# Attention with a fused addition and row maximum, and whole-tensor maxima by a transposed column

**Profiler page.** How to read it: one execution, slowest core, us unless ns; L and a number is a source line. 1 busy time by engine, 2 the same in 40 slices (tenths; PEclk the granted TensorE clock), 3 DMA queues, 4 the chain that set the end, 5 groups by cost and what they waited for, 6 DMA issues and landing times. The chain is left out here.

```text
span 936.4 us, 14776 instructions
## 1 busy us (share of the span) xinstructions
PE 779.8 (83%) x5192; PEld 598.6 (64%) x5200; DVE 691.3 (74%) x1100; ACT 551.1 (59%) x867; POOL 149.8 (16%) x124
## 2 busy tenths in 40 slices
PE   4859999998389999999995583899998956983998
PEld 4738888886268887788983242566666633441998
DVE  1828999998577667676654974787888656994897
ACT  2659998876254455544444462355555534876993
POOL 2710000000202222022207940000000003230000
PEclk9969999999679999999996887699999996997899
DMA  9950000000200000000007398266655000000112
GB/s 239 234 69 1 1 1 1 1 1 0 86 16 1 1 0 0 0 0 0 0 1 183 92 190 215 37 127 122 111 103 104 4 6 0 1 0 0 40 58 83
DMA packets 48614, 49.88 MB, mean 53 GB/s; under 512 B 15961, under 2 KB 44633, under 8 KB 46905
## 3 DMA queue, kind: packets, MB, share of 16 engines
q1 hardware_dynamic: 48561, 49.18, 23.9%
HBM read 33.37 MB, written 15.40 MB: 52 GB/s over the span
## 5 line engine op out<-in xcount | busy, mean ns | idle before, releaser
L892 PE MATMUL c_ps_h<-c_xk,c_wk 128*128 128x512 f32 x384 | 98.8, 408 | 18.7 <-DVE c_xk L831 9.7
L892 PEld LDWEIGHTS c_ps_h<-c_xk,c_wk 128*128 128x128 f32 x384 | 70.9, 193 | 44.4 <-DVE c_square L857 20.0
L1285 DVE TENSOR_REDUCE a_top<-a_ps_s 128x4 f32<-128x480 f32 x128 | 78.1, 650 | 27.9 <-PE a_ps_s L1367 27.0
L900 PE MATMUL c_ps_o<-c_wv,c_squares 128*128 128x256 f32 x768 | 94.2, 284 | 0.0
L1266 ACT ACTIVATE a_probs<-a_ps_p 120x512 f32<-120x512 f32 x128 | 70.1, 590 | 40.7 <-PE a_ps_p L1381 40.5
L900 PEld LDWEIGHTS c_ps_o<-c_wv,c_squares 128*128 128x128 f32 x768 | 92.7, 192 | 0.1
L1713 PE MATMUL o_ps<-w_out,o_hi 128*128 128x256 f32 x256 | 63.9, 290 | 15.8 <-DVE o_lo L1681 15.7
L1367 PE MATMUL a_ps_s<-k_pack,q_pack 97*128 97x120 bf16 x512 | 52.7, 232 | 26.6 <-DVE a_top L1285 14.2
L784 ACT ACTIVATE c_square<-c_ps_h 128x512 f32<-128x512 f32 x64 | 38.3, 598 | 61.7 <-PE c_ps_h L892 58.9
L1367 PEld LDWEIGHTS a_ps_s<-k_pack,q_pack 97*128 97x128 bf16 x512 | 35.7, 104 | 49.6 <-DVE a_top L1285 23.7
L1713 PE MATMUL o_ps<-w_out,o_lo 128*128 128x256 f32 x256 | 62.9, 286 | 0.0
(11 more groups left out here) (263 smaller groups left out, 1836.9 us busy)
## 6 DMA issues: line engine op xcount, KB each, us to landing
q_parts<-p_q_parts SPq DMA_DIRECT2D x24, 256.0 KB, 5.4
q_pack<-q_parts SPq DMA_DIRECT2D x16, 384.0 KB, 5.3
xs<-in_x SPq DMA_DIRECT2D x4, 1024.0 KB, 13.1
q_pack<-q_parts SPq DMA_DIRECT2D x16, 256.0 KB, 6.1
out<-xs SPq DMA_DIRECT2D x16, 256.0 KB, 2.2
k_parts<-k_parts_all SPq DMA_DIRECT2D x12, 240.0 KB, 8.1
k_pack<-k_parts SPq DMA_DIRECT2D x16, 180.0 KB, 5.6
q_pack<-q_parts SPq DMA_DIRECT2D x16, 128.0 KB, 6.3
```

The lines of the kernel that those rows point to most:

```text
L892: last = pe.matmul(ps_h[h % 2][:], w_k[w_part][:, k, h * P:(h + 1) * P], k_parts[x_part][:, k, :], start=(n == 0 and k == 0), stop=(n == l ...
L900: last = pe.matmul(banks[j // 2][:, (j % 2) * C:(j % 2 + 1) * C], acts[:, k, j * P:(j + 1) * P], weight[:, k, :], start=(n == 0 and k == 0 ...
L1285: dve.tensor_reduce(top[:, tile, quad * 4:quad * 4 + 4], ps_s[n % 2][:, 0:4 * S2].rearrange("p (h s) -> p h s", h=4), AX.X, ALU.max, negat ...
```

**Old kernel.**

| | before |
|---|---|
| median of 3 runs | 937.15 us (936.16 to 938.2) |
| profiled execution | 938.23 us, span 936.4 us |
| busy PE / DVE / ACT / POOL | 779.8 / 691.3 / 551.1 / 149.8 us |
| L1285 maxima of scores, 128x480 | x128, 650 ns each, 78.1 us |
| L1312 `heads`, tensor_tensor 128x256 | 416 ns each |
| L1653 high part on ScalarE, 128x512 | two in 1.32 us |
| L1713 output products | 512 products; idle before them 15.8 us, 15.7 of it on `o_lo` |

**Reference program.**

```python
x = x + rwkv(layernorm(x))
x = x + xattn(ctx, layernorm(x), mask)      # 16 heads of 16, softmax, output @ Wo.T
xn = layernorm(x)                           # needs mean and variance of each row of x
def quantize_a16(x):
    amax = jnp.clip(jnp.max(jnp.abs(x)), 1e-08, None)     # one maximum over the whole tensor
    scale = 32767.0 / amax
    return jnp.clip(jnp.round(x * scale), -32768.0, 32767.0) / scale
hidden = gelu(quantize_a16(xn) @ W_in_q + b_in)           # 4096 x 1024
x = x + quantize_a16(hidden) @ W_out_q + b_out
```

**Modification.** In attention, `residual` becomes two `tensor_tensor_reduce`, one a row tile of 256 channels, which add and give the row maximum together; the `bn_stats` move behind the third maximum of the scores, the row minimum behind the seventh. In the hidden and the output pass the reduction over partitions moves from GpSimd to TensorE and VectorE: the column is transposed, broadcast over 128 columns, so that each partition of a PSUM bank holds all 128 values, and VectorE reduces them. In the output pass the first group is rounded in four pieces (1, 1, 2 and 4 chunks), with the high parts in between, instead of two pieces of 4.

```diff
 def residual(b):
-    two = bass.ds(b * TILES, TILES)
     wait(dve, s["wo"], b)
-    dve.tensor_tensor(xs[:, two, :], xs[:, two, :], ps_m[:], ALU.add).then_inc(s["x"], 1)
     for t in range(TILES):
         one = bass.ds(b * TILES + t, 1)
-        wait(dve, s["x"], b)
-        dve.bn_stats(stats[:, one, :], xs[:, one, :])
-    dve.tensor_reduce(x_max[:, two], xs[:, two, :], AX.X, ALU.max)
-    dve.tensor_reduce(x_min[:, two], xs[:, two, :], AX.X, ALU.min)
+        dve.tensor_tensor_reduce(xs[:, one, :], xs[:, one, :], ps_m[:, t:t + 1, :], 1.0, NEG_HUGE, ALU.add, ALU.max,
+                                 x_max[:, one]).then_inc(s["x"], 1)
+def smallest(b):
+    two = bass.ds(b * TILES, TILES)
+    wait(dve, s["x"], b, TILES, TILES - 1)
+    dve.tensor_reduce(x_min[:, two], xs[:, two, :], AX.X, ALU.min)
+def moments(b):
+    for t in range(TILES):
+        one = bass.ds(b * TILES + t, 1)
+        wait(dve, s["x"], b, TILES, t)
         dve.bn_stats(stats[:, one, :], xs[:, one, :])
...
 # step(b, i), after maxima(b + 2, n):
+if n == 2 and within(b - 2, B):
+    moments(b - 2)
 if n == 3 and within(b - 1, B):
     normalise(b - 1, 1 - i, 1)
+if n == 6 and within(b - 2, B):
+    smallest(b - 2)
...
 # after the last step:
 residual(B - 2)
 normalise(B - 1, (B - 1) % 2, 1)
-residual(B - 1)
+for b in (B - 2, B - 1):
+    if b == B - 1:
+        residual(b)
+    moments(b)
+    smallest(b)
...
-def largest_of_all(pool, column, ready, everywhere, done):
-    pool.wait_ge(ready, 1)
-    pool.partition_all_reduce(everywhere, column, P, bass.bass_isa.ReduceOp.max).then_inc(done, 1)
+def column_in_all_rows(pe, column, ident, bank, ready, done):
+    pe.wait_ge(ready, 1)
+    pe.transpose(bank[:, 0:P], column.to_broadcast([P, P]), ident[:]).then_inc(done, 1)
...
 # hidden pass and output pass, VectorE (bank: ps_h[0], ps_all):
 dve.wait_ge(s["everywhere"], 1)
+chain.link(dve.tensor_reduce(all_largest[:], bank[:, 0:P], AX.X, ALU.max))
 chain.link(dve.tensor_scalar(all_largest[:], all_largest[:], 1e-8, None, ALU.max))
...
+PIECES_OF_FIRST = ((0, 1), (1, 2), (2, 4), (4, 8))
+FIRST_ROUNDED_AT = (0, 1, 2, 3)
...
-def rounded(g, half):
-    some = (half * HALF_HC, (half + 1) * HALF_HC)
+def rounded(g, n):
+    some = PIECES_OF_FIRST[n] if g == 0 else (n * HALF_HC, (n + 1) * HALF_HC)
     act.activation(levels(g, *some), part(g, *some), ACT.Copy, scale=h_scale[:, 0:1]).then_inc(s["q"], 1)
 def step(g, i):
     for h in range(ON_SCALAR):
-        wait(act, s["q"], g, 2, h // HALF_HC)
+        if g == 0 and h in FIRST_ROUNDED_AT:
+            rounded(0, FIRST_ROUNDED_AT.index(h))
+        wait_rounded(act, g, h)
         wait(act, s["used"], g, HC, h, back=1)
         act.activation(hi[:, h, :], levels(g, h, h + 1), ACT.Copy, scale=out_back[:, h:h + 1]).then_inc(s["hi"], 1)
-        if h == 1 and within(g + 1):
+        if h == (4 if g == 0 else 1) and within(g + 1):
             rounded(g + 1, 0)
-        if h == 4 and within(g + 1):
+        if h == (5 if g == 0 else 4) and within(g + 1):
             rounded(g + 1, 1)
-rounded(0, 0)
-rounded(0, 1)
...
 # output pass, VectorE: the high parts of chunks 6 and 7
-if h == 1:
-    wait(dve, s["q"], g, 2, 1)
+if h == (3 if isinstance(g, int) and g == 0 else 1):
+    wait_rounded(dve, g, HC - 1)
```

More of the change, by code:

```diff
@@ L1402, in output @@
                     wait(pe, s["heads"], b, OCTETS, OCTETS - 1)
-                    wait(pe, s["x"], b, back=1)
+                    wait(pe, s["x"], b, TILES, TILES - 1, back=1)
                     for t in range(TILES):
@@ L1480, in _ @@
             def _(pool):
-                largest_of_all(pool, one_largest[:], s["column"], all_largest[:], s["everywhere"])
                 pool.wait_ge(s["bias"], 16)
-                pool.wait_ge(s["everywhere"], 1)
+                pool.wait_ge(s["ready"], 1)
                 def add_bias(g, i):
@@ L1526, in _ @@
                 dve.wait_ge(s["everywhere"], 1)
+                chain.link(dve.tensor_reduce(all_largest[:], ps_h[0][:, 0:P], AX.X, ALU.max))
                 chain.link(dve.tensor_scalar(all_largest[:], all_largest[:], 1e-8, None, ALU.max))
@@ L1591, in step @@
                         last.then_inc(s["hid"], 1)
+                column_in_all_rows(pe, one_largest[:], ident, ps_h[0], s["column"], s["everywhere"])
                 transposes(0, 0)
@@ L1604, in output_pass @@
         chain = shared["chain"]
-        xs, hidden, h_largest, w_out, out_back = (shared[n] for n in ("xs", "hidden", "h_largest", "w_out", "out_back"))
+        xs, hidden, h_largest, w_out, out_back, ident = (
+            shared[n] for n in ("xs", "hidden", "h_largest", "w_out", "out_back", "ident"))
+        ps_all = m.ps("o_ps_all")
         one_largest, all_largest, h_scale, h_back = (m.sb(f"o_{n}", [P, 1]) for n in ("one", "all", "scale", "hback"))
@@ L1622, in two, with wait_rounded @@
             return xs[:, bass.ds(g * GT + 2 * k, 2), :]
+        def wait_rounded(eng, g, h):
+            if isinstance(g, int) and g == 0:
+                eng.wait_ge(s["q"], [h < z for a, z in PIECES_OF_FIRST].index(True) + 1)
+            else:
+                eng.wait_ge(s["q"], (g - 1) * 2 + len(PIECES_OF_FIRST) + h // HALF_HC + 1)
         with nc.Block() as block:
@@ L1635, in _ @@
                 sp.wait_ge(s["stored"], 16 * 2 * G)
-            @block.gpsimd
-            def _(pool):
-                largest_of_all(pool, one_largest[:], s["column"], all_largest[:], s["everywhere"])
             @block.scalar
@@ L1668, in _ @@
                 dve.wait_ge(s["everywhere"], 1)
+                chain.link(dve.tensor_reduce(all_largest[:], ps_all[:, 0:P], AX.X, ALU.max))
                 chain.link(dve.tensor_scalar(all_largest[:], all_largest[:], 1e-8, None, ALU.max))
@@ L1705, in _ @@
             def _(pe):
+                column_in_all_rows(pe, one_largest[:], ident, ps_all, s["column"], s["everywhere"])
                 def step(g, i):
```

**Outcome.** The edit saved 1.1% of the run time.

The changed kernel took 927.12 us (median of 4 runs, 926.1 to 927.61) beside 937.67 us for the kernel before (median of 4, 936.16 to 941.21) on the same chip: a ratio of 0.9886, 95% interval 0.9867 to 0.9905, or 10.55 us less. The kernel before owes its median in part to its fourth run, of 941.21 us: beside the 937.11 us of 13 further runs, which stand beside the first experiments, the gain would be 10.0. One of those 13, a slow run of 2681.4 us, counts in no ratio. The profiled execution spans 925.8 us, before 936.4.

The account below looks back on a forecast made before the run. TensorE's fixed order bounds attention, VectorE's waits for GpSimd lie bare on the path, and ScalarE paces the output pass about as TensorE does. 3.2 + 0.5 + 1.2 + 5.1 + 0.6 = 10.6 us gives 926.5 us, range 921.5 to 931.

Parts of the forecast that it names:

- The prediction had 5.1: Output pass, largest magnitude: of the 6.12 us VectorE waits for GpSimd, bare on the path, 5.1 us go.
- 1.0 us for the new way: Hidden and output pass: a transposition and a reduction of 128 columns should take about 1.0 us each.
- TensorE's stall moves rather than goes: Attention: the statistics now lie between third and fourth maximum, which ends near 704.5 instead of 704.74.
- each of 12 steps gains 0.27 us: Attention: 0.27 us saved in each of the 12 steps that have both scores and residual, 3.2 us.
- one short one behind the fourth maximum: Attention: the score product at 704.80 follows the fourth maximum, ending at 704.74, because `residual` holds VectorE from 700.98 to 703.53.
- the danger that it runs for 1.7 us: Attention: fused additions at 1.7 us each, not 416 ns, delay each fourth maximum 1.2 us, 14 us in all; time about 944.
- 0.5 were counted: End of attention: the fused maximum saves about 0.5 us.
- so 1.2 us go: Hidden pass, largest magnitude: of the 2.26 us VectorE waits for GpSimd, bare on the path, 1.2 us go.
- counted at 0.6 us: Output pass, first group in pieces: TensorE starts some 3 us sooner, but only 0.6 us is counted.
- the prediction's own reason: Output pass: ScalarE has the same work before the second group, plus two instructions, and paces the pass about as TensorE does.

Follow-up runs that it names:

- the first experiments: Four follow-ups: bias addition later or first group in halves, against the changed kernel; attention or output column alone, against the kernel before; they share its 13 runs, median 937.11 us.

**Why the prediction came out right.**

It named 926.5 us, with a range of 921.5 to 931, and 927.12 us was measured: 10.6 us were forecast and 10.55 found. Point by point:

- The main cause is the output pass: VectorE stood idle for 6.12 us until GpSimd had reduced one column over the partitions, and no other engine ran anything meanwhile. Transposing the column on TensorE and reducing it on VectorE takes 0.7 us, and the time from the column to the first rounding of `hidden` fell from 7.11 to 1.73 us, or 5.4 us. With this part put alone into the kernel before, the time fell by 6.7 us (ratio 0.9935, 0.9918 to 0.9951), 5.7 of them from the column on in the trace. The prediction had 5.1, with 1.0 us for the new way that it took from no row. What it did not know is why the 6 us were there: with one idle reduction called earlier on GpSimd, the kernel before lost 5.9 us as well, and VectorE's wait shrank to 0.49 us. The trace shows 0.35 to 0.38 us for the reduction itself, and two `MODIFY_POOL_CONFIG` on GpSimd's queue 5.7 to 6.3 us ahead of each reduction that came behind other work, none ahead of the one that came behind another reduction. The Trainium skill states an IRAM load of approximately 6 us at the first call of a freshly loaded GpSimd kernel, with no visible instruction in the profile (GPSIMD Engine Reference, Instruction dispatch). The 5.7 us between `MODIFY_POOL_CONFIG` and the added call agree with it; what is loaded no row shows.
- In attention the prediction said that TensorE's stall moves rather than goes, from the residual to the statistics, and that each of 12 steps gains 0.27 us. The steps went from 10.57 to 10.30 us, so this holds to the hundredth. It read the stall as one short one behind the fourth maximum; the trace before has it mainly one product earlier, 1.03 us behind the third, and the trace after 0.42 us behind the fourth. The fused addition and maximum took 0.41 us for 256 columns plus a read-out of 0.08 us that runs beside the next one, so the danger that it runs for 1.7 us, a figure from no row, did not come. (Its price was also too low by its own terms: two additions of 1.7 us and the statistics take 4.1 us where `residual` took 2.55, so the fourth maximum would have come 1.5 us later, not 1.2.) At the end of the pass 0.6 us went where 0.5 were counted. The stage is 4.2 us shorter in the trace: 3.8 (12 x 0.27 + 0.6) are the change's, and 0.4 went at its start, in products that the change does not touch. The attention part alone gained 2.2 us by the medians (ratio 0.9975, 0.9966 to 0.9985) with the stage 4.1 us shorter in its trace; what separates the two is not explained.
- In the hidden pass the step "so 1.2 us go" failed: it counted GpSimd's wait as pure gain and left out what a relieved GpSimd would start sooner. The wait was indeed cut by 1.4 us, but with the reduction went also the 6.75 us in which GpSimd stood idle between it and its next addition, so that its bias addition started 1.56 us behind the first normalised row instead of 5.81 and ran beside VectorE's `tensor_scalar`, of which four took 3.42 us instead of 1.38. The pass gave back 1.7 us. With the transposed column in the hidden pass alone the kernel before became 0.13% slower (1.0004 to 1.0023); with the bias addition of the changed kernel held until VectorE was through, the four took 1.37 us again. The Trainium skill names a port pair that GpSimd shares with VectorE's two-port modes, which `tensor_scalar` can enter: the instruction that comes first holds it to its end and the other blocks fully (SBUF — State Buffer, Who interferes with whom). The trace agrees with the blocking: the four ended 1.1 us after GpSimd's addition did; no run here shows the mode.
- The four pieces of the first output group were counted at 0.6 us and are worth nothing. TensorE did start 3.0 us sooner, but the prediction's own reason, that ScalarE has the same work to do before the second group, accounts for it: TensorE then waited 3.1 us for parts. With the two halves put back, the time was 927.02 us, beside 927.12.
- That the sum came out to a tenth is partly luck: the 1.7 us lost in the hidden pass and the 0.6 us of the pieces were made up by small gains above the forecast in attention and at the two columns (0.9 us together) and by 1.4 us, in the two traces, ahead of all that was changed.
- The parts put alone into the kernel before do not add up to the whole: 6.7 + 2.2 - 0.9 = 8.0 us, while the changed kernel with its halves put back gained 10.1 us (927.02 beside 937.11). The intervals of the parts (4.6 to 7.7, 1.4 to 3.2, and 0.4 to 2.2 lost) and of the whole (8.6 to 11.7) leave room for chance; whether the parts help each other stays open.

**What to carry to other kernels.**

A short reduction on GpSimd can cost its change-over rather than its work: look at the idle time ahead of it and at `MODIFY_POOL_CONFIG` on its queue, and ask whether another engine can do it or whether an idle call can be made earlier. When an engine is relieved, ask what it now starts sooner and whom that blocks; here a bias addition that nobody waited for ate the gain. And where an engine that starts sooner is fed by one that has no gaps, as TensorE here by ScalarE, the start is worth nothing.

**What the runs showed of the hardware.**

- GpSimd stood idle for 5.85 to 7.51 us at each change between the reduction over partitions and plain additions, in both directions: 5.85 us ahead of the added reduction, and 6.75 to 7.51 us ahead of the bias addition behind the first one, in the four kernels that kept it. Ahead of the reductions two `MODIFY_POOL_CONFIG` stood on its queue; ahead of the additions the trace shows nothing. The second of two reductions in a row ran 0.1 us after its column.
- A transposition of one column, broadcast to 128 columns, in float32 took 0.48 us at half clock and 0.32 us at full clock, and the reduction of the 128 columns from PSUM 0.29 us.
- A granted clock of half speed for a little over 3 us followed a TensorE idle of 2.02 us late in the hidden pass in two of the traces (bias addition later, hidden column alone); in the traces of the kernels before and after the same idle was followed by no dip.
